# Graph attention on eight cores: b computed outside the projection, value rows in 136 halfwords, and another order at joins and in the tail

### Which function is being tuned?

```python
h = jnp.maximum(_layernorm(x, axis=-1), 0.0)
seq = (h @ W_seq).reshape(N, H, DH)
score1 = jnp.einsum('nhd,d->hn', seq, a1)
score2 = jnp.einsum('nhd,d->hn', seq, a2)
scores = leaky_relu(score1[:, :, None] + score2[:, None, :], negative_slope=0.2)
scores = scores + (1.0 - adj)[None, :, :] * MASK_VAL
attn = jax.nn.softmax(scores, axis=-1)
hidden = jnp.einsum('hij,jhd->ihd', attn, seq).reshape(N, D)
hidden = hidden @ W_out + b_out
return x + jax.nn.elu(hidden)
```

### What was edited?

- b of chunks 1 to 3 is no longer part of the projection. GpSimd multiplies a tile of seq by a2 (VectorE does it for the last tile of a chunk), and VectorE sums over each head, one tile later in the order of its work. The weights times a2 and their splits go, and so do 4 or 3 columns of every projection matmul.
- The value rows that TensorE reads in the attention start 136 halfwords apart, not 130. 130 of them are read.
- The bias of the output projection is one matmul of 33 rows (high part in row 0, low part in row 32, zeros between) in place of two of one row.
- The order changes: comparisons one item earlier or later around joins, `differences` ahead of the first eviction of y, `finish` one item later, masks of three late units made ahead of their turn, the comparisons of unit 54 in three parts, the output projection's first pieces spread over three places.
- The last two pieces of the output are 384 and 128 columns wide, not 256 and 256.

```diff
+VROW = 136
...
+BIAS_ROWS, LO_ROW = 33, 32
...
-COLS = (BCOL[0],) + tuple(n * DC for n in CH[1:])
...
+OUT_BEHIND = {UNITS - 2 * NB - 1: (0, 1), UNITS - NB - 3: (2, 3), UNITS - NB - 1: (4, 5)}
+PIECES = [(t, 0, D) for t in range(IT - 1)] + [(IT - 1, 0, BANK), (IT - 1, BANK, D - P), (IT - 1, D - P, D)]
 
 
...
+PARTS_COMPARED = {54: ((126, (7, 0, 1, 2, 3)), (127, (4, 5)), (128, (6,)))}
+LATE_COMPARED = {52: 118, 55: 120, 53: 121, 56: 122, 57: 124, 58: 132, 59: 133, 60: 135, 61: 136, 62: 137, 63: 139}
 
...
-            n = LATE_COMPARED[u] if u in LATE_COMPARED else max(at[u - COMPARE_LEAD], known + 2 * (known == join))
+            n = LATE_COMPARED[u] if u in LATE_COMPARED else max(at[u - COMPARE_LEAD], known + 1 + (known == join))
...
+ONES_AHEAD = {124: 55, 126: 56, 127: 57}
+ONES_ORDER = []
+for n in range(len(ITEMS)):
+    ONES_ORDER += [u for u in MASKED[n] if u not in ONES_AHEAD.values()] + [ONES_AHEAD[m] for m in (n,) if m in ONES_AHEAD]
...
-        wx = sb("wx", [P, 2, K, COLS[0]], F16)
-        wy = sb("wy", [P, 2, K, COLS[1]], F16)
+        wx = sb("wx", [P, 2, K, BCOL[0]], F16)
+        wy = sb("wy", [P, 2, K, BCOL[1]], F16)
...
-        vals_f = sb("vals", [P, V_SLOTS * BLK * 2 * DC])
-        vals = vals_f[:].bitcast(F16).rearrange("p (s j m x d) -> p s j m x d", s=V_SLOTS, j=BLK, m=2, x=2)
+        vals_f = sb("vals", [P, V_SLOTS * BLK * VROW])
+        vals = vals_f[:].bitcast(F16).rearrange("p (s j m e) -> p s j m e", s=V_SLOTS, j=BLK, m=2)
...
-        ones_row = sb("ones_row", [1, P], F16)
+        ones_row = sb("ones_row", [BIAS_ROWS, P], F16)
...
+        b_part = (wst[:, K * BCOL[2]:K * BCOL[2] + BCOL[1]], a_prod[:].rearrange("p h d -> p (h d)")[:, BCOL[2]:2 * BCOL[2]])
...
-        bias = seq_y3[0:1, 0:D]
-        bias_parts = seq_y3[0:1, D:2 * D].bitcast(F16).rearrange("p (x d) -> p x d", x=2)
+        bias = seq_y3[0:BIAS_ROWS, 0:D]
+        bias_parts = seq_y3[0:BIAS_ROWS, D:3 * D // 2].bitcast(F16)
...
-        o_last = (acc[:, 2:3, :], acc[:, 3:4, 0:BANK // 2], yb[:, 0:1, 0:BANK // 2])
+        o_last = (acc[:, 2:3, :], acc[:, 3:4, 0:BANK - P], yb[:, 0:1, 0:P])
...
-                        sp.wait_ge(prod_made, products_of(1))
-                        sp.dma_start(bias, b_out.rearrange("(a d) -> a d", a=1)).then_inc(bias_loaded, 16)
+                        sp.wait_ge(bias_zeroed, 1)
+                        for row in (0, LO_ROW):
+                            sp.dma_start(bias[row:row + 1, :], b_out.rearrange("(a d) -> a d", a=1)).then_inc(bias_loaded, 16)
...
+                def multiply_b(q):
+                    c, t = q // T, tile_at(q)
+                    if q == T:
+                        pool.wait_ge(wlo_made, 2 * K)
+                    pool.wait_ge(y_taken, q - T + 1)
+                    pool.wait_ge(b_taken, q - T)
+                    pool.tensor_tensor(part_of(c), seqs[c % 2][:, 0:CH[c], t, 0:DH],
+                                       a12[:, 1:2, :].to_broadcast([P, CH[c], DH]), ALU.mult).then_inc(b_part_made, 1)
+
...
+                    if c == NP - 1:
+                        pool.wait_ge(prod_made, products_of(1))
+                        pool.memset(bias, 0.0).then_inc(bias_zeroed, 1)
+                    for t in range(T - 1):
+                        multiply_b(c * T + t)
...
-                            pe.wait_ge(wa_lo_made, c)
 
                     if q >= T + 2:
                         pe.wait_ge(y_taken, q - T - 1)
-                        pe.wait_ge(b_taken, q - T - 1)
...
-                        i = multiply(yb[:, q % 2, 0:COLS[c]], hTs[slot(v)], k, weights(c), 0, COLS[c])
+                        i = multiply(yb[:, q % 2, 0:BCOL[c]], hTs[slot(v)], k, weights(c), 0, BCOL[c])
...
-                            for x in range(2):
-                                pe.matmul(o, ones_row[:], bias_parts[:, x, cols], start=x == 0, stop=False)
+                            pe.matmul(o, ones_row[:], bias_parts[:, cols], start=True, stop=False)
...
-                                              vals[:, u % V_SLOTS, j, m].rearrange("p x d -> p (x d)"),
+                                              vals[:, u % V_SLOTS, j, m, 0:2 * DC],
...
-                            pe.wait_ge(b_taken, Q - T)
-                            for k in range(3):
-                                project_out(0, k)
-                        if u == UNITS - NB - 1:
-                            for k in range(3, K - 2):
+                        if u in OUT_BEHIND:
+                            for k in OUT_BEHIND[u]:
...
-                def sum_wa(c, k):
-                    n = K * (c - 1) + k
-
-                    dve.wait_ge(wlo_made, K * c + k + 1)
-                    rows = wst[:, k * BCOL[c]:(k + 1) * BCOL[c]].rearrange("p (h d) -> p h d", d=DH)
-                    dve.tensor_tensor(rows, rows, a12[:, 1:2, :].to_broadcast([P, CH[c], DH]), ALU.mult
-                                      ).then_inc(wa_prod_made, 1)
-                    if k == 0 and c > 1:
-
-                        dve.wait_ge(wa_lo_made, c - 1)
-                    dve.wait_ge(wa_prod_made, n + 1)
-                    dve.tensor_reduce(wa[:, k, 0:CH[c]], rows, AX_X, ALU.add).then_inc(wa_made, 1)
-
-                def take_wa_lo(c):
-                    hi, lo = (w[:, :, BCOL[c]:COLS[c]] for w in weights(c))
-                    dve.wait_ge(wa_hi_made, c)
-                    dve.scalar_tensor_tensor(lo, wa[:, :, 0:CH[c]], W_SCALE, hi, ALU.mult, ALU.subtract).then_inc(wa_lo_made, 1)
-
...
-                    dve.wait_ge(y_done, q + 1)
-                    dve.tensor_scalar(bs[:, H0[c]:H0[c] + CH[c], t], yb[:, q % 2, BCOL[c]:COLS[c]], Y_UNSCALE, None, ALU.mult
-                                      ).then_inc(b_taken, 1)
+                    if q % T == T - 1:
+                        dve.wait_ge(y_taken, q - T + 1)
+                        dve.wait_ge(b_taken, q - T)
+                        dve.tensor_tensor(part_of(c), seqs[c % 2][:, 0:CH[c], t, 0:DH],
+                                          a12[:, 1:2, :].to_broadcast([P, CH[c], DH]), ALU.mult).then_inc(b_part_made, 1)
+                    dve.wait_ge(b_part_made, q - T + 1)
+                    dve.tensor_reduce(bs[:, H0[c]:H0[c] + CH[c], t], part_of(c), AX_X, ALU.add).then_inc(b_taken, 1)
 
...
-                def masks(u):
+                def ones(u):
...
-                    dve.wait_ge(m1_made, u + 1)
+
+                def masks(u):
+                    if u not in ONES_AHEAD.values():
+                        ones(u)
+                    one = m1s[m1_slot(u)].bitcast(U32)
+                    dve.wait_ge(m1_made, ONES_ORDER.index(u) + 1)
...
-                        dve.scalar_tensor_tensor(v[:, :, 1, :], v[:, :, 0, :], -LO_SCALE, prod[:, m], ALU.mult, ALU.add
+                        dve.scalar_tensor_tensor(v[:, :, DC:2 * DC], v[:, :, 0:DC], -LO_SCALE, prod[:, m], ALU.mult, ALU.add
...
-                before = ended = owed = None
+                before = ended = later = owed = None
                 for n, (q, u) in enumerate(ITEMS):
                     y_first = q is not None and n % T and (n > 2 * T or n in (T + 1, T + 2))
                     if before is not None:
@@ -1224,27 +1232,29 @@
                         take_b0(len(B0) - 1)
                     if n and n % T == 0:
                         tops(n // T - 1)
+                        differences(n // T - 1)
                         if q is not None:
                             take_y(q)
-                            take_b(q)
-                        differences(n // T - 1)
                     elif n > T and n % T == 2:
                         factors(n // T - 1)
                     for v in MASKED[n]:
                         masks(v)
+                    if n in ONES_AHEAD:
+                        ones(ONES_AHEAD[n])
                     if y_first:
                         take_y(q)
-                        take_b(q)
                     if n and n % T == 0:
                         products(NB * H0[n // T - 1])
                     for v in MADE[n]:
                         lows(v)
                         if v + 1 < UNITS and v + 1 != NB * H0[CHUNK[(v + 1) // NB]]:
                             products(v + 1)
-                    if ended is not None and ended % 2:
-                        finish(ended // 2)
-                    ended = None
-                    if owed is not None and n % T and n % T != T - 1:
+                    if q is not None and q > T and q % T:
+                        take_b(q - 1)
+                    if later is not None:
+                        finish(later // 2)
+                    later, ended = ended if ended is not None and ended % 2 else None, None
+                    if owed is not None and 3 < n % T < T - 1 and (n % T > 6 or not MASKED[n]):
                         finish(owed)
                         owed = None
                     if q is not None and q < T:
@@ -1266,22 +1276,20 @@
                     if q is not None:
```

(64 more changed lines are left out.)

### Where does the old version spend its time?

How to read it: one execution, slowest core, us unless ns; L and a number is a source line. 1 busy time by engine, 2 the same in 40 slices (tenths; PEclk the granted TensorE clock), 3 DMA queues, 4 the chain that set the end, 5 groups by cost and what they waited for, 6 DMA issues and landing times.

```text
span 684.7 us, 18813 instructions; the slowest of 8 cores (683.1 to 684.7 us)
## 1 busy us (share of the span) xinstructions
PE 667.9 (98%) x7732; PEld 578.3 (84%) x7732; DVE 537.1 (78%) x1081; ACT 521.8 (76%) x912; POOL 73.7 (11%) x45
## 2 busy tenths in 40 slices
PE   6999999999999999999999999999999999998997
PEld 4666666666999999999999999999899999688854
DVE  6897888888898798798378999854989684689835
ACT  5564668886699989898559897971998879578714
POOL 0136545464000000000000000000000000000000
PEclk9999999999999999999999999999999999999999
DMA  8999998952344233233244444371566684000203
GB/s 247 304 317 318 285 293 260 324 206 93 129 151 116 88 109 109 94 110 104 83 124 140 139 126 141 100 238 58 163 180 209 178 213 149 1 18 19 82 25 124
DMA packets 30362, 105.57 MB, mean 154 GB/s; under 512 B 3381, under 2 KB 3893, under 8 KB 30150
## 3 DMA queue, kind: packets, MB, share of 16 engines
q1 hardware_dynamic: 30278, 104.38, 49.4%
HBM read 85.46 MB, written 18.91 MB: 152 GB/s over the span
## 4 chain that ended last, share of the span: by engine, by line
PE 86%; DVE 6%; ACT 4%; issue 3%; DMA 1%; SPq 0%; DVEq 0%; ACTq 0%
PE acc L698 31%; PE yb L616 15%; PE yb L618 15%; PE yb L617 15%; PE acc L611 2%; ACT m L834 2%; PE xT L611 2%; DMA vals<-w_seq 1%; DVE prod L1132 1%; PE acc L681 1%; PE acc L682 1%; PE acc L683 1%; DVE vals L1140 1%; DVE m L1105 1%; ACT seq_x L834 1%
## 5 line engine op out<-in xcount | busy, mean ns | idle before, releaser
L834 ACT ACTIVATE m<-arow,bs 128x512 int8<-128x512 f32 x480 | 301.1, 708 | 7.8 <-DVE bs L1038 5.8
L698 PE MATMUL acc<-vals,m 128*128 128x130 f16 x3968 | 249.6, 220 | 2.4 <-DVE vals L1140 1.7
L698 PEld LDWEIGHTS acc<-vals,m 128*128 128x128 fp8e4 x3968 | 240.8, 97 | 4.3 <-DVE vals L1140 1.8
L616 PE MATMUL yb<-wy,hT 128*128 128x260 f16 (+1 forms) x512 | 133.6, 261 | 1.6 <-DVE bs L1038 1.6
L618 PE MATMUL yb<-wy,hT 128*128 128x260 f16 (+1 forms) x512 | 133.1, 260 | 0.0
L617 PE MATMUL yb<-wy,hT 128*128 128x260 f16 (+1 forms) x512 | 132.9, 260 | 0.0
L616 PE MATMUL yb<-wx,hT 128*128 128x195 f16 (+1 forms) x416 | 115.9, 279 | 3.4 <-DVE wx L1015 2.1
L617 PE MATMUL yb<-wx,hT 128*128 128x195 f16 (+1 forms) x416 | 115.9, 279 | 0.0
L618 PE MATMUL yb<-wx,hT 128*128 128x195 f16 (+1 forms) x416 | 115.9, 279 | 0.0
L853 ACT ACTIVATE vals<-prod 128x520 f16<-128x520 f32 x128 | 75.3, 638 | 37.9 <-DVE prod L1132 25.3
L1140 DVE SCALAR_TENSOR_TENSOR vals<-vals,prod 128x520 f16<-128x520 f16 x128 | 83.3, 692 | 7.1 <-ACT vals L853 7.1
(11 more groups left out here) (192 smaller groups left out, 897.4 us busy)
## 6 DMA issues: line engine op xcount, KB each, us to landing
hT<-hT_by_tile SPq DMA_DIRECT2D x87, 512.0 KB, 4.2
seq_y<-x SPq DMA_DIRECT2D x31, 512.0 KB, 9.6
hT_by_tile<-hT SPq DMA_DIRECT2D x20, 512.0 KB, 7.5
m<-adj SPq DMA_DIRECT2D x12, 512.0 KB, 9.4
arow<-a_by_head SPq DMA_DIRECT2D x16, 256.0 KB, 5.9
wst<-w_out SPq DMA_DIRECT2D x8, 512.0 KB, 6.7
hT_by_tile<-prod SPq DMA_DIRECT2D x6, 512.0 KB, 8.5
hT_by_tile<-hid SPq DMA_DIRECT2D x6, 512.0 KB, 6.8
```

The source lines that it names most:

```text
L616: pe.matmul(y, left[:, 0, k, :], hi[:, k, c0:c1], start=k == 0, stop=False)
L698: i = pe.matmul(acc[:, it, m * 2 * DC:(m + 1) * 2 * DC], mask[:, j, it * P:(it + 1) * P], vals[:, u % V_SLOTS, j, m].rearrange("p x d -> p ...
L834: i = act.activation(m1s[m1_slot(u)][:, j, :].bitcast(I8), arow[:, h % AROW_SLOTS, :], ACT.Sign, bias=bs[:, h, b * BLK + j:b * BLK + j + 1])
```

### How fast was the old version?

| | before |
|---|---|
| median of 3 runs | 687.25 us (686.57 to 761.73) |
| the profiled execution | 686.49 us, span 684.7 us |
| TensorE matmul busy | 667.9 us (98%), 7732 matmuls |
| VectorE busy | 537.1 us (78%) |
| ScalarE busy | 521.8 us (76%) |
| GpSimd busy | 73.7 us (11%), 45 instructions |
| granted TensorE clock, by core | 0.998 to 1.000 |
| shares of the chain that ended last | TensorE 86%, VectorE 6%, ScalarE 4%, issue 3%, DMA 1% |

### What happened to the run time?

Slower: a run takes 1.6% more time than it did.

The changed kernel takes 697.82 us (median of 4 runs, 697.41 to 698.17), against 686.91 us for the kernel before in the same comparison: a ratio of 1.0162, with a 95% interval of 1.0142 to 1.0182. It is slower by about 11 us. Some runs, like the one of 761.73 us of the kernel before, are much slower, with some cores at a lower granted clock (0.815 in a later one of 795.22 us); the ratios leave them out.

The account below looks back on a forecast made before the run. TensorE was taken as the bound, busy for 667.9 of 684.7 us at full granted clock. Columns 3.3, bias 2.1, stride 2.6 and waits 1.5 sum to 9.5 us off 687.25, about 677.5 us; 671.5 to 684.5 held 8 times in 10.

Parts of the forecast that it names:

- nearly idle: GpSimd, nearly idle after the first quarter, takes the products of b; no cost of its own in the sum.
- Waits: TensorE at the projection waits only for y, no longer for b evictions; joins and tail together save 1.5 us.
- off the path except at the joins: VectorE: reductions add some 20 us, removed weight work takes 17 off; only joins cost, counted within the 1.5 us.
- The rival of the prediction: GpSimd's products and VectorE hinder each other, TensorE waits in each unit: 702 us; slower by over 2% had chance 0.03.
- the row stride: Attention matmuls: value rows starting 272 bytes apart give back up to 5.3 us or nothing, held about equal; 2.6 counted.
- Columns: Projection matmuls in chunks 1 to 3 lose the b columns, 7680 columns in all: 3.3 us saved.
- bias: Output projection: one 33-row matmul of about 0.27 us replaces two one-row matmuls taking 0.53; 2.1 us saved in all.

### Why was the prediction wrong?

The prediction was 677.5 us, 9.5 us less than before; the kernel took 697.8 us, 11 us more. It stayed within 2%, to which the prediction gave a chance of 0.82, but on the other side of the time before.

**The main cause, and the step that failed: the prediction gave GpSimd the products of b because it was "nearly idle", and put the cost of turning GpSimd to them at nothing. GpSimd needs 7 to 9 us between the maximum over all nodes and its next product, and 6 us between a product and the next maximum.** In the changed kernel the first product behind the three joins started 7.8, 8.8 and 9.1 us after GpSimd's last other work, with its operand ready long before. VectorE, which sums the products in a fixed place of its order, stood for 3.6, 4.5 and 5.7 us, and the evictions of y stood behind it. TensorE waited 18.8 us for these evictions and for VectorE's read-out of the attention sums, against 3.5 us for evictions and read-out before. With the first three products of each chunk moved to VectorE and nothing else changed the kernel took 687.1 us, 0.2% below the kernel before in place of 1.6% above, and the three chunks took 3.4, 3.9 and 4.7 us less. With those of tiles 26 to 30 moved as well, so that GpSimd turns to the last maximum in time, it took 682.0 us, 0.7% below. These two moves turn a loss of 11 us into a gain of 5.

The traces name what stands at the start of each such gap: an instruction MODIFY_POOL_CONFIG in GpSimd's queue, right behind its last work of the other kind. The changed kernel has it at each of seven turns, up to 596.8 us; the kernel before has its last one at 166.5 us. The Trainium skill bears on this place: the GPSIMD Engine Reference, section 2.1 (Instruction dispatch), says that the first call to a freshly loaded kernel pays a load of about 6 us, with no instruction of its own in the profile. The gaps of 5.8 to 6.5 us ahead of a maximum agree with it; those ahead of a first product, 6.9 to 9.1 us, are longer. That a load of code fills them is the page's word: the traces show the instruction and the gap.

**The same turn at the other end.** In the kernel before, the last maximum ran within 0.3 us of its operand. After, it started 3.3 us behind it, TensorE waited 2.0 us for the first values behind the last join and ran at 1.2 GHz for some 3 us after that. With 93 products added to the kernel before that nobody reads, the time rose by 1.3%; without those of the first three and the last five tiles it rose by 0.1%, inside the uncertainty. What these eight tiles a chunk cost is thus the late maximum (5.1 us late with the 93 products), or what GpSimd's products do to VectorE near a join, or both; the two were not separated.

**Waits: forecast 1.5 us less, found 17 us more.** This is the term of the prediction's sum that had the wrong sign. The projection does wait only for y now. But y stands in VectorE's order, the order now has an instruction that waits for GpSimd, and so a wait for b was turned into a wait for y. A granted clock of 0.990 to 0.995 in place of 0.998 to 1.000 came with the standing: after 3.8 us without work, one attention unit took 5.4 us in place of 3.8. How the loss divides can be estimated against the kernel of 682.0 us, which does the same matmuls: the changed kernel stood 34.0 us in place of 23.1 and was busy for 661.7 in place of 656.9. So some 11 us of the difference are standing and some 5 the lower clock.

**VectorE "off the path except at the joins": missed in chunk 1.** There VectorE had no pause before the change either, from 184 to 210 us. Each tile now has a reduction of 0.41 us in place of an eviction of 0.15 us. Even with the first products on VectorE, and no wait for GpSimd from 172 to 212 us, TensorE stood 3.3 us at 206 us, where it did not stand before (the three products themselves, 0.41 us each, are part of VectorE's load there). So part of the gain is lost to VectorE's load, also in the kernels of 687.1 and 682.0 us: in the latter TensorE is busy for 11.0 us less and stands 6.3 us longer than in the kernel before.

**The rival of the prediction, GpSimd and VectorE hindering each other in each unit:** the slowing is there, but in the middle of a chunk its cost doesn't show. The two masks of the units took 78.0 and 49.5 us in place of 72.9 and 43.1. With 69 unread products in the middle of the chunks VectorE was busy for 16.6 us more, and the kernel as fast as before (ratio 1.0007). The Trainium skill, SBUF — State Buffer, section Terms, calls the port pair that VectorE and GpSimd share exclusive and held for a whole instruction. The traces fit it: the first mask, 1.21 us as a rule, took up to 1.75 us beside a product, and a product of 0.65 us took up to 1.8 beside VectorE's work.

**The gains on TensorE came, and the one from the row stride was larger than counted.** Columns, bias and stride were to save 8.0 us; the kernel of 682.0 us saves 11.0. With the starts of the value rows 136 halfwords apart as the only change an attention matmul fell by 1.7 ns, 128 of them from 7.64 to 7.42 us; the prediction had allowed up to 1.3 and counted half. That is 7.0 us on TensorE, of which 4.1 us reached the end. In the kernel of 682.0 us TensorE was busy for 656.9 us, 4.8 less than in that kernel: the projection's columns, forecast 3.3 us (24 matmuls of a tile of chunk 1 take 2.62 us in place of 2.67), and the bias, whose matmul takes 0.32 us where two took 0.53, so 0.21 less and not the 0.26 of the forecast: 7 x 0.21 and a little for the two narrow pieces, about 1.6 us.

What stays open: what the new order of comparisons, masks and `finish` (VectorE's closing work on a pair of heads) gives or takes, as no run changed it alone, and what divides the cost at the ends of a chunk.

### What carries over to other kernels?

An engine that is idle is not an engine that is ready: look at how long GpSimd took, in the trace at hand, from one kind of work to the other, before an engine that works in a fixed order is made to wait for it. Where such a turn can't be avoided, give the first and last items of a stage to another engine, so that the turn falls where nobody waits. In these traces a turn shows as MODIFY_POOL_CONFIG in GpSimd's queue, so its rows can be counted before and after a change. And when a wait is taken from one tile, ask which instruction stands in front of the new releaser in its engine's order.

### What did the runs show of the hardware?

- GpSimd: 5.8 to 6.5 us from a tensor operation to the next maximum over partitions, 6.9 to 9.1 us from there to the next product of two tensors. It is paid at each change between the two, not once: seven times in the changed kernel, each with a MODIFY_POOL_CONFIG at its start. A fill behind the maximum ran at once (172.52 us, 0.3 us behind the start of the maximum at 172.25), and a fill between two maxima brought no such instruction (the kernel with all products on VectorE has one pair, at 165.0 us, for its four maxima). The turn starts when the last work ends, not when the operand comes: with 6 us or more between them, the maximum started within 0.2 us of its operand.
- Row starts: the same 130 columns of 16 bits, read from starts 260 bytes apart, took 58.4 ns a matmul, and from starts 272 bytes apart 56.7. Which alignment matters was not tried; 272 is a multiple of 16.
